# Scores of query tile 0 issued between the key and the query projection in an eight-core attention and expert layer

### What is the reference?

```python
q, k, v = einsum('bim,mhd->bhid', h, wq / wk / wv)   # h: 4 x 512 x 256, 16 heads of 128
q, k = rope(q), rope(k)
s = einsum('bhid,bhjd->bhij', q * mult, k * mult) - 1e30 * (i < j)
p = softmax(s)
r = einsum('bhid,hdm->bim', einsum('bhij,bhjd->bhid', p, v), wo)
x = x + ga * r
```

### Which lines change?

In passes 1 to 13 only the scores of tile 1 are issued where both stood. Those of tile 0 are issued inside the projection of head j+2, behind its key half and ahead of its query half. Passes 0, 14 and 15 are as before.

```diff
-            def project_qk(m):
+            def project_qk(m, between=None):
                 pe.wait_ge(wlo_qk, m + 1)
                 reach(pe, roped, m)
                 j = m % 2
                 for c in range(C):
                     mm3(PS[:, BK_K, :], qk_hi[:, j, c, 0], qk_lo[:, j, c, 0], h_hi[:, c, :], h_lo[:, c, :],
                         c == 0, c == C - 1)
+                if between is not None:
+                    between()
                 for c in range(C):
                     last = mm3(PS[:, BK_Q, 0:Q], qk_hi[:, j, c, 1], qk_lo[:, j, c, 1],
                                own(h_hi[:, c, :]), own(h_lo[:, c, :]), c == 0, c == C - 1)
...
-            def score(m):
+            def score(m, which):
                 pe.wait_ge(rotlo_done, m + 1)
-                for t in tiles(m):
+                for t in which:
...
-                score(j)
+                split = 0 < j < H - 2
+                score(j, tiles(j)[:1] if split else tiles(j))
                 if j == 0:
                     project_v(PIECES.index(VALUES[j][0]))
                 if j + 2 < H:
-                    project_qk(j + 2)
+                    project_qk(j + 2, between=(lambda: score(j, tiles(j)[1:])) if split else None)
```

### What does the profiler show before the change?

How to read it: one execution, slowest core, us unless ns; L and a number is a source line. 1 busy time by engine, 2 the same in 40 slices (tenths; PEclk the granted TensorE clock), 3 DMA queues, 4 the chain that set the end, 5 groups by cost and what they waited for, 6 DMA issues and landing times.

```text
span 211.1 us, 3661 instructions; the slowest of 8 cores (209.1 to 211.1 us)
## 1 busy us (share of the span) xinstructions
PE 195.7 (93%) x1196; PEld 170.8 (81%) x1196; DVE 146.1 (69%) x329; ACT 139.7 (66%) x303; POOL 125.6 (60%) x76
## 2 busy tenths in 40 slices
PE   7399999898999998999999999988989999999993
PEld 2247778786988896998888989873979999999993
DVE  1876899769976699678679769578395525252654
ACT  2481587985798997878778878778237565564230
POOL 0083738875889998995779970006037977886000
PEclk9859999999999999999999999999699999999999
DMA  5999930999103006009200000000610651620001
GB/s 145 279 268 335 316 146 5 240 284 260 59 0 99 3 9 192 0 12 318 74 3 0 2 0 3 0 3 0 183 42 0 227 221 62 243 75 0 0 3 50
DMA packets 6498, 21.96 MB, mean 104 GB/s; under 512 B 848, under 2 KB 1360, under 8 KB 6480
## 3 DMA queue, kind: packets, MB, share of 16 engines
q1 hardware_dynamic: 6480, 21.73, 33.9%
HBM read 21.46 MB, written 0.26 MB: 103 GB/s over the span
## 4 chain that ended last, share of the span: by engine, by line
PE 65%; DVE 15%; issue 6%; ACT 5%; POOL 4%; DMA 3%; SPq 1%; DVEq 0%; ACTq 0%; POOLq 0%
PE PS L378 17%; PE PS L380 16%; PE PS L379 16%; PE PS L455 5%; PE PS L385 3%; DMA id_f<-ident 3%; PE PS L441 3%; DVE sinx L908 3%; DVE sinx L909 3%; PE PS L579 3%; POOL rot_f L1153 2%; ACT prob L682 2%; POOL rot_lo L1126 2%; DVE o_lo L891 1%; DVE PS L916 1%
## 5 line engine op out<-in xcount | busy, mean ns | idle before, releaser
L1126 POOL TENSOR_TENSOR gu_lo<-raw_gu,gu_hi 128x768 fp32r<-128x768 f32 x16 | 30.0, 1888 | 23.7 <-ACT gu_hi L616 23.7
L1126 POOL TENSOR_TENSOR rot_lo<-rot_f,rot_hi 128x768 fp32r<-128x768 f32 x14 | 25.8, 1843 | 16.7 <-ACT rot_hi L616 16.7
L1153 POOL TENSOR_TENSOR rot_f<-cosx,sinx 128x768 f32<-128x768 f32 x14 | 28.9, 2062 | 3.8 <-DVE sinx L909 3.7
L1092 DVE SCALAR_TENSOR_TENSOR hv<-PS,w_tok,sil 128x96 f32<-128x96 f32 x56 | 13.9, 311 | 23.7 <-PE PS L380 23.7
L682 ACT ACTIVATE prob<-PS,negmax 128x512 f32<-128x512 f32 (+1 forms) x32 | 18.4, 578 | 14.4 <-DVE negmax L916 14.4
L905 DVE TENSOR_TENSOR cosx<-PS,rope_sb 128x768 f32<-128x768 f32 x16 | 15.3, 957 | 15.9 <-PE PS L380 15.9
L1126 POOL TENSOR_TENSOR qk_lo<-raw_qk,qk_hi 128x512 fp32r<-128x512 f32 x16 | 21.7, 1360 | 4.1 <-ACT qk_hi L616 4.0
L378 PE MATMUL PS<-gu_hi,h_hi 128*128 128x384 f32 x64 | 22.4, 350 | 0.1
L455 PE MATMUL PS<-probT,vals 128*128 128x256 f32 (+3 forms) x120 | 20.2, 311 | 2.5 <-ACT prob L682 2.5
L378 PE MATMUL PS<-h_hi,qk_hi 128*128 128x512 f32 (+1 forms) x64 | 21.8, 341 | 0.4 <-DVE sinx L909 0.2
L379 PE MATMUL PS<-gu_lo,h_hi 128*128 128x384 f32 x64 | 22.2, 347 | 0.0
(11 more groups left out here) (124 smaller groups left out, 564.6 us busy)
## 6 DMA issues: line engine op xcount, KB each, us to landing
raw_gu<-wgu SPq DMA_DIRECT2D x8, 768.0 KB, 6.0
raw_qk<-wqk SPq DMA_DIRECT2D x8, 512.0 KB, 5.5
raw_d<-wd SPq DMA_DIRECT2D x8, 384.0 KB, 6.1
raw_v<-wv SPq DMA_DIRECT2D x4, 512.0 KB, 9.9
raw_o<-wo SPq DMA_DIRECT2D x4, 512.0 KB, 11.5
wcols_sb<-wcols SPq DMA_DIRECT2D x2, 512.0 KB, 8.8
rope_sb<-rope SPq DMA_DIRECT2D x1, 768.0 KB, 12.5
xn<-x SPq DMA_DIRECT2D x2, 256.0 KB, 4.3
```

The source lines that it names most:

```text
L1126: return nc.gpsimd.tensor_tensor(dst, src, hi.bitcast(F32), ALU.subtract)
L1153: nc.gpsimd.tensor_tensor(rot_f[:, :], cosx[:, :], sinx[:, :], ALU.add).then_inc(rotated, 1)
```

### What were the times without the change?

| | |
|---|---|
| median of 3 runs | 212.98 us (212.5 to 214.58) |
| profiled execution, its own time | 212.87 us |
| its span, slowest core | 211.1 us (cores 209.1 to 211.1) |
| TensorE matmul busy (PE) | 195.7 us, 93% |
| VectorE (DVE) / ScalarE (ACT) / GpSimd (POOL) busy | 146.1 / 139.7 / 125.6 us |
| twelve heads, 37.8 to 125.0 us: PE busy | 83.17 of 87.20 us |
| chain that ended last: share of PE | 65% |

### What was expected?

TensorE was taken to bound the attention stage, busy 83.2 of 87.2 us. Added waits of 8 x 1.0 + 3 x 0.2 + 2 x 0.2 = 9 us gave 222 us, range 217 to 225.5 us.

### Faster or slower?

Change in run time: +2.4%.

| | before | after |
|---|---|---|
| median | 212.74 us (211.75 to 214.58, 4 runs) | 217.94 us (217.44 to 218.45, 4 runs) |
| ratio, 95% interval | | 1.0235 (1.0159 to 1.031) |
| profiled execution: its time, span of the slowest core | 212.87, 211.1 us | 217.44, 215.7 us |
| first to last value product (heads 1 to 15) | 37.97 to 134.95: 96.98 us | 40.07 to 141.13: 101.06 us |

A forecast was written before the change was run, and what follows sets the result against it.

The forecast's parts named there:

- the mechanism named for it: Value product writes the PSUM bank of tile 0's scores, so waits for their later exponential, about 0.9 to 1.1 us.
- It costs about 1.0 us per head, eight times: At the value product directly behind the query projection: TensorE waits for tile 0's exponential, 8 x 1.0 us.
- Three heads with value weights on VectorE pay 0.2 us each, the others lose nothing else: Heads 3, 4, 7: value weights' low half already delays row maxima, perhaps 0.2 us each; heads 8, 13 also 0.2 each.
- Later users slide by the same amount and keep their slack: Behind the value product: rotated low halves and transposes come about 0.9 to 1.1 us later, keeping their slack.
- The other side of the forecast: VectorE's queue already delays row maxima in most heads, so time stays 213 us; within 1% had chance 0.06.

The follow-up runs named there:

- covering TensorE's wait alone: The changed kernel with the value-projection piece issued ahead of the value product in heads 2 to 7 and 9 to 12: 215.56 us, ratio 1.0153.
- relieving GpSimd alone: The changed kernel with the next head's rotated high part made between the two exponentials on ScalarE in heads 1 to 13: 217.23 us, ratio 1.0238.

### Why the forecast held, and where its steps missed

The forecast was 222 us (217 to 225.5), measured 217.94 us, just above the lower end of the range. The direction and the mechanism named for it hold; the size was too large by nearly a factor of two (9 us forecast, 5.2 measured). Two terms of the sum were mis-sized, a third was left out, and one step was wrong.

**Main cause: moved by one key projection (1.39 us), tile 0's scores deliver their exponential too late for the value product, and in the narrow heads (those without a value piece of 512 columns) at the same time too late for GpSimd.** TensorE waits 7.3 us in 11 heads for the exponential, against 2.5 us in 3 heads before. The value product waits because its result lies in the PSUM bank that holds tile 0's scores, which the exponential still reads. The Trainium skill, page "PSUM — Partial Sum Buffer", section "PSUM bank collisions raise a hardware error", says why such a wait must stay: two engines that access the same bank in the same quadrant (32 partitions) at once raise an error, even at different columns. No run here took the wait away, so none shows that.

**That the loss comes from these two waits is shown by removing them.** With a piece of the value projection put between the query projection and the value product, and the rotated high part made between the two exponentials so that GpSimd gets it earlier, the kernel took 213.03 us (ratio 1.0005, 0.9979 to 1.0032), scores still in their new place. With the scores moved by half the distance (0.69 us) it took 212.06 us.

**"It costs about 1.0 us per head, eight times": the price was somewhat too high.** In the kernel after, 1.66 us pass from the start of the last score matmul (68.62) to the value product (70.28); the forecast had 73.12 to 74.9, 1.78 us, and rounded up. Its estimate of 0.2 us for the time that tile 0's exponential had queued behind tile 1's was too low: from row maximum to the end of the exponential it is 1.08 us now (69.05 to 70.13) against 1.41 us before, a queue of 0.33 us. The value product stands 0.95 us behind the last query matmul instead of 0.13 (73.84 to 73.97), a cost of 0.82 us per head. Heads with a value piece of 512 columns and no wait before show it as a whole: 7.2 to 8.0 us. The forecast also read the 0.14 us between the end of the exponential and the value product as time to spare; with TensorE waiting the same step takes 0.15 us (70.13 to 70.28), so it is the hand-over itself. What was to spare lay in queueing behind tile 1: 2.24 us from the last score matmul to the value product before, 1.66 us when nothing queues, which leaves 0.58 us. A move by 0.69 us, little more than that, cost nothing that can be measured.

**"Three heads with value weights on VectorE pay 0.2 us each, the others lose nothing else": the sum left out what the change takes away.** If each of the 11 heads pays 0.82 us, the loss is 9.0 us. But the kernel before already waited 2.5 us for exponentials in three heads, and held tile 0's scores back 1.6 us in four heads for the low part of the attention output, a wait that is not there after. 9.0 - 2.5 - 1.6 = 4.9 us, close to the 4.75 us by which the heads became longer. Head by head: the eight heads for which the forecast had 8.0 us became 4.85 us longer, and only those that had waited for nothing before by about 0.8. Of the three for which it had 0.2 us each, two became 0.58 and 0.37 us shorter (7.97 to 7.39, 8.38 to 8.01; before they waited 1.17 and 1.04 us), and the third, head 4, paid 0.83 us in full: its value weights took VectorE 1.42 us and not 2.00, and its value product had not waited. I had the waits of before and counted only the cost; that the sum of 9 us equals 11 x 0.82 us is chance. How far the second wait is worth its 1.6 us stays open: taking it out of the kernel before by exchanging two of VectorE's low parts gave 212.73 us, no gain, since its waits for exponentials grew from 2.5 to 5.0 us.

**"Later users slide by the same amount and keep their slack": wrong.** The rotated high part stands behind tile 0's exponential in ScalarE's queue, and behind it GpSimd's rotated low part (1.83 us) and the next low key and query weights (1.47 us), for which the next key projection waits. With the scores behind the key projection this closes to a ring of 7.41 us per head; TensorE's own turn in a narrow head, with its wait, is 7.33 us. One hides the other, so this miss cost the forecast at most the 0.1 us per narrow head between the two, but it decides what a repair brings: covering TensorE's wait alone gave 215.56 us, relieving GpSimd alone 217.23 us, both together 213.03 us. The kernel before, with the value piece moved in the same way, is not held by such a ring: 212.06 us, with heads as short as 6.64 us.

**The other side of the forecast** (row maxima held back by VectorE's own queue in most heads, 213 us) did not come: VectorE stood idle ahead of tile 0's maximum (0.99 us in head 5 of after).

### What carries over to other kernels?

Where a product shares a PSUM bank with scores that others still read, an instruction moved by less than its consumers' slack is free and moved by more is paid once per turn: with 0.58 us of slack, 0.69 us cost nothing that can be told from the noise here, 1.39 us cost 5 us. Do not read the slack off the last gap ahead of the consumer: here that gap was the hand-over of 0.15 us, and the slack lay in the queues on the way. Before pricing such a move, follow the late result into every in-order queue and add up the closed rings, also those that the chain of waits does not name: here a ring of 7.41 us and a turn of TensorE of 7.33 us hid each other, and the repairs, each alone, brought less than half or nothing. And count the waits that stand in the rows of before: a later issue also takes waits away.

### What did the runs show of the hardware?

VectorE's subtractions with both inputs in SBUF took very different times, according to what GpSimd had begun before them. A 128x256 one of 0.42 us took 1.24 us in the kernel before (timeline, head 9 to 10):

```profile
99.65 1.29 POOL L1126 TENSOR_TENSOR qk_lo<-raw_qk,qk_hi 128x512 fp32r<-128x512 f32 x1
99.99 1.24 DVE L891 TENSOR_TENSOR o_lo<-raw_o,o_hi 128x256 fp32r<-128x256 f32 x1
```

After the change it starts just ahead of GpSimd's instruction and takes 0.42 us, while GpSimd's takes 1.50 us instead of 1.29:

```profile
111.56 0.42 DVE L894 TENSOR_TENSOR o_lo<-raw_o,o_hi 128x256 fp32r<-128x256 f32 x1
111.62 1.50 POOL L1129 TENSOR_TENSOR qk_lo<-raw_qk,qk_hi 128x512 fp32r<-128x512 f32 x1
```

The 128x512 subtraction of the value weights ended 0.56 us behind the GpSimd instruction that had begun before it, in the kernel before (GpSimd 48.30 to 50.37, VectorE 48.93 to 50.93) and after (49.94 to 51.43, 50.55 to 51.99): 2.00 us behind a long one, 1.44 us behind a short one. In the kernel before with the attention output's low part first it was 2.33 us, behind a rotated sum that had begun only 0.27 us earlier (49.08 to 51.13 us). The Trainium skill, page "SBUF — State Buffer", section "Who interferes with whom", says that a VectorE instruction with two SBUF inputs contends with a GpSimd one that reads SBUF, and that the order of issue decides who waits; these rows agree, in both directions: the instruction that began second is the one that took longer, 1.24 us instead of 0.42 on VectorE, 1.50 us instead of 1.29 on GpSimd. VectorE's busy time fell from 146.1 to 142.3 us with the change, at the same work. Whether that gave any time back is not shown: after the change VectorE stood idle ahead of tile 0's row maximum.

TensorE's granted clock dropped for about 4 us on some cores, behind the attention. On the slowest core of before it was 1.00 until 148 us, 0.65 from 148 to 150, 0.50 (the lower level, 1.2 of 2.4 GHz) from 150 to 152, and 1.00 again from 152; in the 2 us ahead of the drop TensorE was busy 1.13 us. From the last value product to the end of the span this core took 76.15 us. Core 1 of the same execution kept 1.00 from 140 to 170 us and took 74.5 us, and so did the slowest core of after, 74.57 us; core 5 of after had the same drop and took 76.1 us. So the drop cost about 1.6 us here and came with either kernel. In the pair of profiles it fell on the slowest core of before alone: the spans differ by 2.10 + 4.08 - 1.58 = 4.6 us, the medians by 5.2.
